# A GNN layer: a second edge tile per turn out of a gather, taken by column copies from a turned table in SBUF

### Which function is being tuned?

```python
h = jnp.maximum(_layernorm(x, axis=-1), 0.0)
# in the layer, with node_features = h:
src_feat = node_features[src]
msg = jnp.concatenate([src_feat, edge_features], axis=-1)   # 64 + 16
msg = jax.nn.gelu(msg @ W1 + b1)
msg = msg @ W2 + b2
agg = jax.ops.segment_sum(msg, dst, num_segments=12500)
h2 = jnp.concatenate([node_features, agg], axis=-1) @ W3 + b3
h2 = gelu(layernorm(h2) * ln_scale + ln_bias)
return x + h2 + node_features
```

### What does the change do?

The lane table's second spared tile goes to the main chunk `SPARE2` (step 9), so 50 gathers fall away. In its place, tile 3 of the dense chunk comes from `table_T`, a turned copy of the table in SBUF (128 partitions x 6,272 columns of f32: column `c` holds two nodes of 64 features, one above the other). For each of the 128 edges ScalarE copies one column, addressed by a register and scaled by 1 for the half that is meant and 0 for the other (`parity`), and one matmul with `fold` adds the two halves and turns the tile into the edge part in PSUM. ScalarE issues 24 single-row DMAs in a turn instead of 48, SyncE 104 instead of 80, now addressed by bytes; both in 9 batches instead of 8, the ninth at place 0 of the turn. The table is turned in seven slabs during the last mixed rounds, the lists and the parities are made on VectorE, and the stored node part (`q`) for the final stage is loaded wholly after the last burst.

```diff
-SPARE = 1
-BATCHES = 8
-SP_ROWS = 80
+SPARE, SPARE2 = 1, 9
+SP_ROWS = 104
 ACT_ROWS = P - SP_ROWS
-SP_PARTS, ACT_PARTS = 4, 2
+SP_PARTS = 4
+BATCHES = 9
+
+
+def portions(n):
+    ends = [n * i // BATCHES for i in range(BATCHES + 1)]
+    return [(ends[i], ends[i + 1]) for i in range(BATCHES)]
+
+
+SP_AT, ACT_AT, COLS_AT = portions(SP_ROWS), portions(ACT_ROWS), portions(P)
...
+    lists_dram = nc.dram_tensor("lists_dram", (S + 1, 2 * P), I32, kind="Internal").ap()
+    parity_dram = nc.dram_tensor("parity_dram", (S + 1, 2 * P), F32, kind="Internal").ap()
...
+    table_bytes = table.rearrange("n h -> (n h)").bitcast(U8)
+    by_low = table[0:TURNED * P, :].rearrange("(r p) h -> p r h", p=P)
...
+        table_T = sb("table_T", [P, COLS])
+        raw = table_T[:, COLS - RAW * T * H:COLS]
...
+        parity = sb("parity", [P, P])
+        cols = sb("cols", [P, P])
+        fold = sb("fold", [P, H])
...
+        GAP = bass.ds((T - 2) * H, H)
+
+        def registers(engine, values, top):
             _, found = nc.values_load_multi_w_load_instructions(
-                rows_list[0:1, i * n:(i + 1) * n], engines=bass.OrderedEngineSet([engine]), min_val=0, max_val=N - 1,
+                values, engines=bass.OrderedEngineSet([engine]), min_val=0, max_val=top,
                 skip_runtime_bounds_check_because="src names a node")
             return found
+
+        def row_at(row):
+            return table_bytes[bass.ds(row, 4 * H)]
+
+        def slot_row(e):
+            return rows[e:e + 1, SLOTS, FAR].bitcast(U8)
+
+        def sp_rows_landed(q):
+            return 16 * sum(hi - lo for i, (lo, hi) in enumerate(SP_AT) if i * SP_PARTS // BATCHES == q)
+
+        LAST_ROW = (N - 1) * 4 * H
...
             def load_list(b):
-                sp.dma_start(sp_list[:], far_row[bass.ds(b, 1), 0:SP_ROWS]).then_inc(sp_list_landed, 16)
+                sp.dma_start(sp_list[:], lists_dram[bass.ds(b, 1), 0:SP_ROWS]).then_inc(sp_list_landed, 16)
+
+            def load_parity(b, first=False):
+                if not first:
+                    sp.wait_ge(cols_ready, BATCHES * b)
+                for half in range(2):
+                    sp.dma_start(parity[half * H:half * H + H, :],
+                                 parity_dram[bass.ds(b, 1), half * P:half * P + P].broadcast_to([H, P])).then_inc(
+                                     parity_landed, 16)
 
             def fetch_rows(b, i, first=False):
-                n = SP_ROWS // BATCHES
+                lo, hi = SP_AT[i]
                 if i == 0:
                     sp.wait_ge(sp_list_landed, 16 * b + 16)
                     if not first:
                         sp.wait_ge(msg_ready, super_chunk(b - 1, TURN) + 1)
                     sp.nop(nofuse=True)
-                for j, row in enumerate(row_values(mybir.EngineType.SP, sp_list, i, n)):
-                    e = i * n + j
-                    sp.dma_start(rows[e:e + 1, SLOTS, FAR], table[bass.ds(row, 1), :]).then_inc(
-                        sp_far_landed[i * SP_PARTS // BATCHES], 16)
+                for j, row in enumerate(registers(mybir.EngineType.SP, sp_list[0:1, lo:hi], LAST_ROW)):
+                    sp.dma_start(slot_row(lo + j), row_at(row)).then_inc(sp_far_landed[i * SP_PARTS // BATCHES], 16)
                 if i == BATCHES - 1:
                     load_list(b + 1)
 
-            def mixed_round(i, build=0, last=False):
+            def load_slab(u):
+                if not isinstance(u, int) or u > 0:
+                    sp.wait_ge(slab_turned, u)
+                sp.dma_start(sq[:, 0:PER * H].rearrange("p (r h) -> p r h", h=H),
+                             by_low[:, bass.ds(u * PER, PER), :]).then_inc(slab_landed, 16)
...
-                if j % 2 == 0 and j // 2 < FB - 1:
-                    load_q(j // 2, q_back)
-                if 2 <= j < 2 + BATCHES:
+                if 2 <= j < 1 + BATCHES:
...
+                    if d == 0:
+                        fetch_rows(s, BATCHES - 1)
+                    if d == 1 and not last:
+                        load_parity(s + 1)
...
-            load_q(FB - 1, last_q_back)
+            for i in range(FB):
+                load_q(i)
...
-            for n in range(RAW * SLOTS, MAIN0):
+            for n in range(RAW * SLOTS, MAIN0 - 1):
                 gather(n, ring(n), T, rows_landed[ring(n)])
-            with pool.Fori(0, S) as i:
+            gather(MAIN0 - 1, ring(MAIN0 - 1), T - 1, part2_landed)
+
+            def super_round(s, last=False):
                 for d in range(STEPS):
                     k = ring(MAIN0 + d)
                     if d == SPARE:
-                        gather(super_main(i, d), k, T - 1, part_landed)
+                        gather(super_main(s, d), k, T - 1, part_landed)
+                    elif d == SPARE2 and not last:
+                        gather(super_main(s, d), k, T - 1, part2_landed)
                     else:
-                        gather(super_main(i, d), k, T, rows_landed[k])
+                        gather(super_main(s, d), k, T, rows_landed[k])
+
+            with pool.Fori(0, S - 1) as s:
+                super_round(s)
+            super_round(S - 1, last=True)
...
             def fetch_rows(b, i, first=False):
-                n = ACT_ROWS // BATCHES
+                (lo, hi), (col, end) = ACT_AT[i], COLS_AT[i]
                 if i == 0:
                     act.wait_ge(act_list_landed, 16 * b + 16)
+                    act.wait_ge(parity_landed, 32 * b + 32)
                     if not first:
                         act.wait_ge(msg_ready, super_chunk(b - 1, TURN) + 1)
+                        act.wait_ge(u_ready, super_chunk(b - 1, TURN) + 1)
                     act.nop(nofuse=True)
-                for j, row in enumerate(row_values(mybir.EngineType.Activation, act_list, i, n)):
-                    e = SP_ROWS + i * n + j
-                    nc.scalar.dma_start(rows[e:e + 1, SLOTS, FAR], table[bass.ds(row, 1), :]).then_inc(
-                        act_far_landed[i * ACT_PARTS // BATCHES], 16)
+                found = registers(mybir.EngineType.Activation, act_list[0:1, lo + col:hi + end], LAST_ROW)
+                for j, row in enumerate(found[0:hi - lo]):
+                    nc.scalar.dma_start(slot_row(SP_ROWS + lo + j), row_at(row)).then_inc(act_far_landed, 16)
+                for j, node in enumerate(found[hi - lo:]):
+                    e = col + j
+                    node = nc.s_assert_within(node, 0, COLS - 1, skip_runtime_bounds_check_because="src names a node")
+                    one = nc.scalar.activation(cols[:, e:e + 1], table_T[:, bass.ds(node, 1)], ACT.Copy,
+                                               scale=parity[:, e:e + 1])
+                one.then_inc(cols_ready, 1)
                 if i == BATCHES - 1:
                     load_list(b + 1)
...
+            def copy_slab(u, i):
+                act.wait_ge(slab_turned, u + 1)
+                act.wait_ge(raw_h_ready, i)
+                nc.scalar.copy(table_T[:, bass.ds(u * (PER // 2) * P, PER // 2 * P)],
+                               ps_table_T[:, 0:PER // 2 * P]).then_inc(slab_copied, 1)
...
-            def dense_edge_part(b, at):
+            def dense_edge_part(b, at, far=True):
                 pe.wait_ge(edge_landed[SLOTS], 16 * b + (16 * RAW + 16))
-                nc.tensor.matmul(ps_edge[at][:, 0:T * H], edge[:, SLOTS, :], w_edge[:], start=True,
-                                 stop=True).then_inc(u_ready, 1)
+                if not far:
+                    nc.tensor.matmul(ps_edge[at][:, 0:T * H], edge[:, SLOTS, :], w_edge[:], start=True,
+                                     stop=True).then_inc(u_ready, 1)
+                    return
+                nc.tensor.matmul(ps_edge[at][:, 0:T * H], edge[:, SLOTS, :], w_edge[:], start=True, stop=False,
+                                 skip_group_check=True)
+                pe.wait_ge(cols_ready, BATCHES * b + BATCHES)
+                nc.tensor.matmul(ps_edge[at][:, GAP], cols[:], fold[:], start=False, stop=True,
+                                 skip_group_check=True).then_inc(u_ready, 1)
...
+            def turn_slab(u, i):
+                pe.wait_ge(slab_landed, 16 * u + 16)
+                pe.wait_ge(q_ready, i)
+                if not isinstance(u, int) or u > 0:
+                    pe.wait_ge(slab_copied, u)
+                for r in range(PER // 2):
+                    last = nc.tensor.transpose(ps_table_T[:, r * P:(r + 1) * P], sq[:, r * 2 * H:(r + 1) * 2 * H], ident[:])
+                last.then_inc(slab_turned, 1)
...
+            SPARED = (ring(MAIN0 + SPARE), ring(MAIN0 + SPARE2))
+
+            def super_argument(s, d, c, at, last=False):
                 k, r = ring(MAIN0 + d), 2 * s + (MAIN0 + d) // SLOTS
-                if d != SPARE:
-                    argument(s + (MAIN0 + d) // SLOTS - 1 if k == ring(MAIN0 + SPARE) else r, k, c, at)
-                    return
```

(151 more changed lines are left out.)

73 lines of the change are left out of this document (41 added, 32 removed).

### What does the profiler show before the change?

The page is one execution under the profiler, slowest core; times in us unless marked ns, Lnnn a source line. Parts: engine busy times, 40 slices in busy tenths (PEclk is TensorE's granted clock), DMA queues, the critical chain, the costliest instruction groups (busy, mean ns, idle before and its releaser), DMA issues.

```text
span 3638.2 us, 88125 instructions
## 1 busy us (share of the span) xinstructions
PE 3168.3 (87%) x17646; PEld 1735.8 (48%) x18002; DVE 1775.9 (49%) x3851; ACT 503.3 (14%) x1294; POOL 2697.2 (74%) x2845
## 2 busy tenths in 40 slices
PE   2556698999999999999998999899999899999996
PEld 2444444445444544444444544454445454544455
DVE  5532344545454545454545454454445445445455
ACT  3321111111111111111111111111111111111112
POOL 7777777777777777777777777777777777777771
PEclk8555699999999999999999999999999999999995
DMA  7222321121211121111111111111121111111212
GB/s 210 70 64 62 74 42 40 38 43 39 42 40 42 40 42 40 42 40 42 40 42 40 42 40 41 40 42 40 41 41 41 40 42 40 39 43 38 43 38 45
DMA packets 189590, 173.64 MB, mean 48 GB/s; under 512 B 72491, under 2 KB 129147, under 8 KB 188690
## 3 DMA queue, kind: packets, MB, share of 16 engines
q0 software_dynamic: 90960, 95.79, 14.0%
q1 hardware_dynamic: 93209, 72.86, 7.4%
q10 hardware_dynamic: 4902, 0.63, 0.1%
HBM read 152.81 MB, written 16.21 MB: 46 GB/s over the span
## 4 chain that ended last, share of the span: by engine, by line
POOL 65%; issue 23%; PE 6%; DMA 2%; DVE 2%; DVEq 1%; POOLq 1%; ACT 0%; ACTq 0%
POOL rows L549 63%; PE psum L865 3%; POOL raw L538 1%; PE psum L926 1%; DMA rows<-table,idx 1%; PE psum L846 1%; DMA raw<-in_x,side_all 0%; DVEq L1091 0%; POOLq L546 0%; PE psum L806 0%; DVEq L1088 0%; DVE hot L1071 0%; PE psum L814 0%; POOLq L547 0%; DVE region L1142 0%
## 5 line engine op out<-in xcount | busy, mean ns | idle before, releaser
L549 POOL DMA_INDIRECT rows<-table,idx x2770 | 2635.9, 952 | 846.2 <-issue 838.3
L865 PE MATMUL psum<-region 128*128 128x512 bf16 x9590 | 2213.2, 385 | 19.0 <-issue 8.7
L865 PEld LDWEIGHTS psum<-region 128*128 128x128 bf16 x9945 | 979.0, 99 | 1247.1 <-issue 190.3
L846 PE MATMUL psum<-hot,msg 128*65 128x64 f32 x6250 | 521.4, 235 | 313.4 <-DVE hot L1071 304.8
L846 PEld LDWEIGHTS psum<-hot,msg 128*65 128x65 f32 x6250 | 489.5, 149 | 498.4 <-DVE hot L1071 413.6
L1071 DVE TENSOR_TENSOR hot<-dst_all,psum 128x320 f32<-128x320 f32 x625 | 304.8, 488 | 748.2 <-issue 748.2
L660 ACT ACTIVATE msg<-rows 128x320 f32<-128x320 f32 x564 | 265.4, 471 | 2755.9 <-DVE rows L1056 2338.3
L1142 DVE TENSOR_TENSOR region<-region,psum 128x896 bf16<-128x896 int32 x510 | 517.4, 1015 | 6.5
L1056 DVE TENSOR_TENSOR rows<-rows,psum 128x320 f32<-128x320 f32 x514 | 249.2, 485 | 512.5 <-DMA rows<-table,idx 497.9
L806 PE MATMUL psum<-w_edge,edge 81*128 81x320 f32 x1128 | 456.9, 488 | 23.6 <-issue 23.3
L1085 DVE TENSOR_TENSOR sums_all<-sums_all,psum 65x64 f32 x625 | 135.7, 217 | 380.4 <-PE psum L846 359.1
(11 more groups left out here) (136 smaller groups left out, 544.2 us busy)
## 6 DMA issues: line engine op xcount, KB each, us to landing
rows<-table SPq DMA_DIRECT2D x4000, 0.2 KB
rows<-table,idx POOLq DMA_INDIRECT x2770
rows<-table ACTq DMA_DIRECT2D x2400, 0.2 KB
edge<-in_edge_t SPq DMA_DIRECT2D x564, 40.0 KB
region<-in_side_row SPq DMA_DIRECT2D x51, 256.0 KB
region<-in_side_row SPq DMA_DIRECT2D x51, 64.0 KB
hT_dram<-hT SPq DMA_DIRECT2D x10, 312.5 KB, 3.2
hT<-hT_dram SPq DMA_DIRECT2D x10, 312.5 KB
```

The lines of the kernel that those rows point to most:

```text
L549: nc.gpsimd.indirect_dma_start(out=rows[:, k, t * H:(t + 1) * H], out_offset=None, in_=table[0:N, :], in_offset=bass.IndirectOffsetOnAxis( ...
L846: last = nc.tensor.matmul(ps_seg[0:H + 1, 0:W], msg[:, at, t, :], hot[:, t, :], start=(t == 0), stop=(t == T - 1))
L865: last = nc.tensor.matmul(ps_dense[t][:, 0:G * H], lane_hot[half][:, a - lo, :], lanes[:, a, piece, :], start=(a == 0 and piece == 0), sto ...
```

### What were the times without the change?

| | |
|---|---|
| median of 3 runs | 3646.16 us (3644.4 to 3647.64) |
| profiled execution: its own time | 3640.0 us |
| its span | 3638.2 us |
| granted TensorE clock, mean over the span | 0.921 of full speed |
| TensorE busy | 3168.3 us (87%) |
| GpSimd busy | 2697.2 us (74%), 2770 gathers |
| VectorE busy | 1775.9 us (49%) |
| ScalarE busy | 503.3 us (14%) |

### What was predicted before the run?

The prediction took SyncE's and ScalarE's queues to bound the turn at about 63.5 us: 50 x 2.4 = 120 us more, plus some 10 us at the start and end, giving 3775 us, range 3595 to 3920 us.

### Did it help?

Change in run time: +24.2%.

The changed kernel takes 4527.4 us (4522.96 to 4533.79, 4 runs) against 3645.28 us before: 1.2421 times as long, 95% interval 1.2406 to 1.2436. That is 882 us more, where I had forecast some 130 us more (3775 us).

A forecast was written before the change was run, and what follows sets the result against it.

The forecast's parts named there:

- GpSimd's gathers set the pace before, and 50 fewer are worth 62 us if nothing else becomes the pace: GpSimd's row gathers, one every 1.25 us: leaving out one per turn, 50 in all, saves 62 us, giving a 59.9 us turn.
- The queues of SyncE and ScalarE become the pace: In each turn, these two queues rather than GpSimd's gathers set the time, at about 63.5 us.
- SyncE needs 60 to 67 us a turn, a row falling from 0.40 to 0.33 us: SyncE's nine batches with 104 rows, standstill and last landing: about 60 us with the cheapest row (0.26), 67 with 0.33 us.
- ScalarE needs 57 to 71 us a turn: ScalarE's queue: nine batches of 4.9 to 6.5 us plus about 13 us of messages and tail make 57 to 71 us.
- row DMAs, with the gaps: ScalarE's single-row DMAs: 2.7 rows a batch at 0.9 us, 8.1 us a turn.
- A copy costs 0.12 to 0.15 us: ScalarE's column copies, 14 a batch: 0.12 to 0.15 us each, from five short copies in 0.58 us.
- About 13 us of a turn for messages and its tail: ScalarE's time outside its nine batches: about 13 us a turn for messages and the turn's tail.
- Seventeen registers cost 2.3 to 3.5 us, by scaling from six in 1.23 and ten in 1.75 us: ScalarE's register load in each batch, 17 registers instead of 6: 2.3 to 3.5 us, estimated from ScalarE's and SyncE's medians.
- A turn of 63.5 us, and a range up to 3920 us: The whole turn, set by SyncE's and ScalarE's queues: about 63.5 us, 50 x 2.4 = 120 us more; range 3595 to 3920 us.
- 10 us more at the start and end: Outside the turns, at the kernel's start and end: some 10 us more.
- The other side, about 3600 us, if both queues come in at their cheapest: Strongest way to a faster kernel: both queues at their cheapest, GpSimd stays the pace, about 3600 us; chance of faster 0.37.

### Why the kernel became slower, and why the forecast of 3775 us missed

**The main cause: register loads from lists that do not begin at a multiple of 16 bytes.** ScalarE's queue became the pace of the turn, with 79.5 us where GpSimd's gathers had set 61.2 us. The change gives ScalarE one load of 16 to 18 registers in each of nine batches. Six of the nine begin at an entry that is no multiple of four, and take 3.6 to 4.1 us where the other three take 1.2 to 1.4 us, 27.1 us in a turn. Cutting the lists of both queues at multiples of four entries, with as many entries in all, brought ScalarE's loads to 11.2 us (SyncE's from 18.6 to 8.2 us), the turn from 79.5 to 64.4 us, and the time from 4527 to 3771 us: 756 of the 882 us. The remaining cause is the place of the ninth batch, right ahead of the fold matmul: while TensorE does the fold, a burst and a window, ScalarE, the pace of the turn, waits 8.1 us in the median. With the batches one place earlier as well, all the work kept, the kernel took 3568.5 us, 1.94% less than the kernel before. Leaving out ScalarE's column copies instead gave back 793 us (one run, 3734.5 us), since it takes work off the same queue; but with all the copies in place, aligned lists and the moved batches are enough to remove the whole loss.

- *GpSimd's gathers set the pace before, and 50 fewer are worth 62 us if nothing else becomes the pace.* Right. With aligned lists and the batches moved the turn is 59.95 us, about 48 x 1.25 us, and the kernel is 70 us faster than before.
- *The queues of SyncE and ScalarE become the pace.* Right for ScalarE, and the reason for the forecast's side. In the changed kernel the chain of work that ended last has 65% on ScalarE and its queue and 6% on GpSimd, which had 65% before. SyncE's queue was the pace only once the column copies were left out.
- *SyncE needs 60 to 67 us a turn, a row falling from 0.40 to 0.33 us.* Right. Twelve rows take 3.8 us, and the register step ahead of each is gone from the trace. With the column copies left out, SyncE's queue is the pace, at 63.3 us. Six of its nine loads are slow too.
- *ScalarE needs 57 to 71 us a turn.* This is the step that failed: it needed 79.6 us. Its terms, in us a turn:

| term | forecast | measured |
|---|---|---|
| nine register loads | 21 to 31 (2.3 to 3.5 each) | 27.1 |
| row DMAs, with the gaps | 8.1 (0.9 a batch) | 10.8 |
| 128 column copies | 15 to 19 (0.12 to 0.15 each) | 24.7 |
| messages and the turn's tail | 13 | 16.9 |

- *A copy costs 0.12 to 0.15 us.* The largest miss of the sum: 14 copies take 2.70 us, 0.193 us each, 24.7 us a turn and not 15 to 19 us. I took the price from copies with nothing but immediates; these read their scale from a column in SBUF, and last 279 ns instead of 190 ns. The Trainium skill, "ScalarE: Activation LUTs", section "What ACT_TABLE_LOAD costs", says that an ACTIVATE takes 186 ns + 0.833 ns an element, each [128,1] pointer operand adds about 93 ns, and neighbours overlap by about 93 ns. By that section of the Trainium skill the copies would start an estimated 187 ns apart, and the trace agrees, with 185 ns in the median. The copies need not have cost time: once the lists were aligned and the batches moved, all 128 of them fitted beside GpSimd's 59.95 us.
- *About 13 us of a turn for messages and its tail.* Too low: 16.9 us lie outside the nine batches, 8.1 us of them the wait behind the fold matmul. I had noted that the dense chunk now waits for the last batch, but had only counted it for SyncE's rows. For ScalarE the same dependence runs the other way as well: the pace-setting engine must wait for what TensorE does between its last batch and the message that lets the next one begin. With the batches moved it was 13.0 us.
- *Seventeen registers cost 2.3 to 3.5 us, by scaling from six in 1.23 and ten in 1.75 us.* The mechanism was wrong, and the sum came out right by luck. Both medians were of two kinds of load: SyncE's ten registers took 1.13 and 2.27 us in turns, batch by batch, ScalarE's six 0.92 and 1.52 us, because every second batch began at a multiple of 16 bytes. I read min, median and max as scatter and a cost per register. In fact a register costs about 0.06 us in a fast load (16 in 1.20 us, 20 in 1.43 us) and about 0.2 us in a slow one. The mean of the nine, 3.0 us, lies in my range because three were fast and six slow; the choice between 11 and 27 us a turn was made by where the list was cut, and that choice is what decides whether the kernel loses 882 us or some 130 us. By the same luck the kernel with aligned lists alone took 3771 us, next to the 3775 us that I had forecast for another reason.
- *A turn of 63.5 us, and a range up to 3920 us.* My own terms for ScalarE gave 57 to 71 us, and I took a value near their middle. Three of the four terms were too low and the fourth was not too high, so nothing made up for them. The range was narrower than its terms: 3920 us stands for a turn of about 66.5 us, though the terms reached 71 us.
- *10 us more at the start and end.* Low: some 16 us in the profiled executions. The first gather of the turns starts at 486.9 us, before at 488.5 us: making the lists, turning the table and copying the slabs cost nothing there. From the last gather to the end it is 101.5 us in place of 84.2 us.
- *The other side, about 3600 us, if both queues come in at their cheapest.* That was the right rival, but it did not need the cheapest price for everything: it needed lists cut at multiples of four entries and the ninth batch elsewhere, and then took 3568.5 us.

Not run: the moved batches with the lists left as they were, so what the place alone is worth while the loads are slow isn't measured; and the lists aligned on one queue only, so how the 756 us divide between ScalarE's and SyncE's loads isn't either. Where the lists start in SBUF isn't shown: the multiples are counted from each list's first entry.

### What carries over to other kernels?

When the same instruction shows two durations, sort them by their place in the loop before scaling their median: what looks like scatter is often an operand's address. Cut or pad lists that are loaded to registers so that each load begins at a multiple of 16 bytes, and where it is free, holds a multiple of four registers. Price each instruction from one with the same kinds of operands. And add up the queue of an engine (loads, DMA issues, register steps), not its busy time, and put its work where the engine would otherwise wait for the others, not ahead of the instruction that they wait for.

### What did the runs show of the hardware?

- A load of several registers from SBUF depends on its first address. ScalarE: 16 registers 1.20 us from a multiple of 16 bytes, 3.6 us from others. SyncE: 12 registers 0.94 us and 2.66 us, 10 registers 1.13 us and 2.27 us (twelve, a multiple of four, are faster than ten from such an address). On ScalarE 17 registers take as long as 20, 1.44 and 1.43 us. 8 bytes are not enough: SyncE's load from entry 10 begins at byte 40 of the list and takes 2.27 us.
- The Trainium skill, "DMA: Bandwidth & Descriptors", section "Latency and other measured facts", gives a `tensor_load` a floor of about 600 ns. The traces here have loads of one register on VectorE in 306 ns (line 1088 of the kernel before), so the measurement decides: a load can be shorter than that here.
- A single-row DMA addressed in bytes leaves out the 37 ns register step; with the gap behind it a row goes from 0.40 to 0.33 us on SyncE.
- The mean granted clock of TensorE was lower where the engine had waited more: 0.98 in the window before (552 of 600 us busy), 0.89 in the changed kernel (463 us busy), and 1.00 in the kernel with aligned lists and moved batches (563 us busy). One stretch of the changed kernel shows what a wait can cost: TensorE was busy for 1.20 of the 8 us ahead of the fold matmul at a mean granted clock of 0.54, nearly all at the lower of its two levels (1.2 GHz), and the burst of 18 matmuls behind it took 5.24 us (mean clock 0.75), where 18 of the same matmuls had taken 4.05 us at a clock of 1.00 (2.4 GHz):

```profile
1912.27 4.05 PE L984 MATMUL psum<-region 128*128 128x512 bf16 x18
...
1928.00:1936.00 8.00, 1.20 (x9) 0.67 (x7) 1.70 (x3) 3.25 (x16) 4.71 (x5) 0.54 0.11 21
1936.00:1942.00 6.00, 5.84 (x27) 2.68 (x27) 0.65 (x2) 0.67 (x2) 3.77 (x4) 0.75 0.16 34
1912.00:1917.00 5.00, 4.32 (x20) 1.76 (x18) 2.57 (x6) 2.92 (x15) 3.78 (x4) 1.00 0.23 48
```
